# Normalising the queries with tokens on partitions, and moving a layer: one attention and feed-forward block on one core

## The chip, the cores and the metric

The kernel runs on one core of a Trainium2 chip. The metric is the device time of one execution in microseconds, the median of three runs. The engines are TensorE (PE, matmuls and 128x128 turns), VectorE (DVE), ScalarE (ACT), GpSimd (POOL) and SyncE (SP, which issues the DMAs); each has its own list of instructions and waits for the others by semaphores.

## The reference

Eight batches of 512 tokens with 256 channels go through an attention layer and a feed-forward layer. Cut to what is computed:

```python
h = layernorm(x) * (1 + ca) + sa
q, k, v, a, g = split(h @ w_in.T, 5)              # 16 heads of 16 channels
q = q * rsqrt(mean(q * q, axis=-1) + eps)         # per token and head
k = tanh(k); a = clip(sigmoid(a + 2.0), 0.6, 0.9995)
memory = scan_in_chunks_of_64(a, k * v)           # along the tokens
y = gate * (q * memory) + (1 - gate) * v          # gate = sigmoid(g)
x = x + ga * (y @ w_out.T)
h = layernorm(x) * (1 + cb) + sb
hid = silu(h @ wq_gate) * (h @ wq_up)             # ternary weights, 1024 wide
x = x + gb * (rms_norm(hid) @ wq_proj)
```

## The kernel before, in words

A batch is 512 tokens: four tiles of 128 tokens, and in the other layout, with channels on partitions, two halves of 128 channels by 512 tokens (`h` in the code). An fp32 factor is held as an fp16 high and low part (`h1_hi`, `h1_lo`), so the attention projection takes six products of 128x512 for each of its ten channel tiles, in the order A, K, V, G, Q (`ORDER`), and the feed-forward layer takes eight for each of its eight hidden tiles, four for gate and four for up.

The order of the work is written out by hand, one list for each engine, and a loop carries two batches at once: while batch b is in its attention part, batch f = b - 1 is in its feed-forward layer. A step of the loop on PE is `project(b, f)` with the turn of batch f's second normalisation inside (L1102), then `gate_up(f, m, b)` for eight m (L1181) with the query sums of batch b behind the first (L1144), then `ffn_out` (the spread of the query factors, L1154, half of the down products, L1197, the turn of batch b+1's first normalisation, the squares of the hidden layer, L1190, the other half of the down products), then `output_projection(b)` (L1164). Batches 0 and 1 stand ahead of the loop, written out; between their products PE also turns and sums the six units of ternary weights. The last batch stands behind the loop.

Four PSUM banks (`ring`) serve the projection and gate/up in turn; `turn` takes the turns, `rows` the down products. ACT takes the results out of `ring` (`evacuate`), computes `silu` (L522) and the high half of `hidden` (L528); DVE computes `hidden` (L811), its low half (L818), the recurrence and the normalisations (L707); POOL takes the square roots of the normalisations (L335), adds the second residual (L362), and computes the query factor's reciprocal root by a Newton chain of thirteen instructions of 128x64 (L342 to L352), which starts from a seed that DVE makes (L753).

The query is normalised in the layout with channels on partitions: the sums over 16 channels are products of the squared query with a selecting matrix, which put tokens on partitions; the factors are widened to 16 copies each by ACT (L517) and turned back by PE, and DVE multiplies (`query_scale`, L776) before `combine` (L784, L787).

What makes a PE instruction wait is written in its list, as in `gate_up`, which needs a bank that DVE and ACT have read two tiles before:

```python
if m >= 2:
    pe.wait_ge(silu_ok, f * NH + m - 1)
    pe.wait_ge(hid_ok, f * NH + m - 1)
```

and in `down`, which needs low halves 6, 7 and 8 at its products 1, 13 and 15:

```python
if t == 0 and m in (0, NH - 2, NH - 1):
    done = max(m + 1, NH - 2)
    pe.wait_ge(lo_ok, f * NH + done)
```

## Time and profile before

| | |
|---|---|
| median of three runs | 428.32 us (428.21 to 430.31) |
| the profiled execution | 428.16 us |
| its span | 426.4 us |
| granted TensorE clock, mean | 0.992 |
| PE busy | 393.4 us, 92% |
| DVE busy | 364.6 us, 86% |
| ACT busy | 230.6 us, 54% |
| POOL busy | 115.2 us, 27% |
| chain that ended last | PE 66%, DVE 23%, issue 7% |

Durations in the rows are those of one instruction from its start to its end; PE instructions overlap by about 0.16 us, so the distance of two starts is what one costs. The span begins with the first instruction.

### The profile page before, as it was taken

The numbers are of one execution on the slowest core, as the hardware profiler recorded it, in microseconds if no ns is written. First come the engines' busy times: TensorE is split into PE (matmuls) and PEld (weight loads), VectorE is DVE, ScalarE is ACT, GpSimd is POOL, SyncE is SP. The second block draws the span as 40 slices with busy tenths as digits, with TensorE's granted clock in tenths as the row PEclk, the third lists the DMA queues.
The fourth block names the chain that finished last, engine by engine and source line by source line (L and its number), as shares of the span: only waits on it lengthen the run. The fifth ranks groups of instructions, "written<-read, shape, count | busy, mean of one in ns | idle before, by whom it ended". The sixth has DMA issues, their size and how long they took to land.

```text
span 426.4 us, 7034 instructions
## 1 busy us (share of the span) xinstructions
PE 393.4 (92%) x2372; PEld 246.7 (58%) x2377; DVE 364.6 (86%) x814; ACT 230.6 (54%) x392; POOL 115.2 (27%) x164
## 2 busy tenths in 40 slices
PE   1888789686999999999999999999999999999996
PEld 0545455342875568555955486547755685557656
DVE  3979997879888998799888988899879967898874
ACT  1669856865428652676348732865176525770460
POOL 2041830061050504033130504060404231241300
PEclk9899999899999999999999999999999999999999
DMA  7993020000010000100010001000100001000001
GB/s 262 363 354 107 1 101 0 2 1 0 2 51 1 0 2 2 49 0 0 0 49 0 0 0 49 0 0 0 48 1 0 0 0 50 0 2 2 27 24 49
DMA packets 13553, 17.02 MB, mean 40 GB/s; under 512 B 456, under 2 KB 12256, under 8 KB 13280
## 3 DMA queue, kind: packets, MB, share of 16 engines
q1 hardware_dynamic: 13536, 16.80, 11.8%
q8 instruction: 10, 0.16, 0.2%
q14 instruction: 7, 0.06, 0.0%
HBM read 12.59 MB, written 4.21 MB: 39 GB/s over the span
## 4 chain that ended last, share of the span: by engine, by line
PE 66%; DVE 23%; issue 7%; DMA 1%; ACT 1%; POOL 1%; POOLq 0%; DVEq 0%; SPq 0%; ACTq 0%
PE ring L1122 20%; PE ring L1181 18%; PE rows L1197 8%; PE ring L1164 6%; PE ring L1190 5%; DVE hidden_all L818 3%; PE turn L1102 3%; PE rows L1144 3%; DVE wraw L811 2%; DMA recur<-in_L_attn_w_in_dram 1%; DVE stats L684 1%; DVE wout_ga L793 1%; DVE xn L707 1%; DVE ffn_g L837 1%; DVE row_peak L673 1%
## 5 line engine op out<-in xcount | busy, mean ns | idle before, releaser
L1181 PE MATMUL ring<-ffn_in,wguT 128*128 128x512 f16 x512 | 115.3, 382 | 6.7 <-DVE ffn_in L715 4.2
L1181 PEld LDWEIGHTS ring<-ffn_in,wguT 128*128 128x128 bf16 x512 | 49.9, 99 | 67.3 <-issue 7.1
L1122 PE MATMUL ring<-h_hi,win_hi 128*128 128x512 f16 x160 | 60.6, 379 | 1.7 <-issue 1.7
L1122 PE MATMUL ring<-h_hi,win_lo 128*128 128x512 f16 x160 | 60.6, 379 | 0.0
L1122 PE MATMUL ring<-h_lo,win_hi 128*128 128x512 f16 x160 | 60.6, 379 | 0.0
L1197 PE MATMUL rows<-wprojT,hidden_all 128*128 128x256 bf16 x480 | 56.4, 273 | 3.1 <-DVE hidden_all L818 3.0
L522 ACT ACTIVATE wraw<-ring,now_f 128x512 f32<-128x512 f32 x64 | 43.9, 686 | 25.6 <-PE ring L1181 25.6
L811 DVE SCALAR_TENSOR_TENSOR wraw<-ring,now_f,wraw 128x512 f32<-128x512 f32 x64 | 47.4, 741 | 7.2 <-PE ring L1181 6.5
L1197 PEld LDWEIGHTS rows<-wprojT,hidden_all 128*128 128x128 f16 x480 | 46.3, 98 | 10.5 <-DVE hidden_all L818 5.3
L818 DVE TENSOR_TENSOR hidden_all<-wraw,hidden_all 128x512 f16<-128x512 f32 x64 | 45.5, 711 | 0.2
L528 ACT ACTIVATE hidden_all<-wraw 128x512 f16<-128x512 f32 x64 | 39.9, 623 | 4.6 <-DVE wraw L811 4.6
L357 POOL TENSOR_TENSOR wraw<-wraw,half_neg 128x4 f32<-128x4 f32 x8 | 10.1, 1258 | 104.0 <-DVE wraw L827 104.0
L482 ACT ACTIVATE decay<-ring,one_col,now_p 128x512 f32<-128x512 f32 x16 | 12.3, 776 | 44.6 <-PE ring L1122 44.6
L342 POOL TENSOR_TENSOR q_rs<-seed,seed_add 128x64 int32<-128x64 int32 x8 | 5.4, 670 | 111.4 <-DVE seed L753 111.4
L335 POOL TENSOR_TENSOR rstd<-var_eps,half_neg 128x4 f32<-128x4 f32 (+1 forms) x17 | 17.7, 1041 | 56.5 <-DVE var_eps L696 56.0
L1164 PE MATMUL ring<-wout_ga,query 128*128 128x256 f32 x128 | 29.4, 382 | 1.3 <-DVE query L787 0.9
L1190 PE MATMUL ring<-hidden_all 128*128 128x256 f16 x256 | 29.3, 273 | 0.0
L1122 PEld LDWEIGHTS ring<-h_hi,win_hi 128*128 128x128 f16 x160 | 15.6, 98 | 19.5 <-issue 2.6
L459 ACT ACTIVATE h<-turn,now_h 128x512 f32<-128x512 f32 x16 | 12.4, 776 | 26.7 <-PE turn L1102 26.7
L1190 PEld LDWEIGHTS ring<-hidden_all 128*128 128x128 f16 x256 | 25.0, 98 | 3.0
L1164 PEld LDWEIGHTS ring<-wout_ga,query 128*128 128x128 f32 x128 | 23.5, 190 | 5.5 <-DVE query L787 1.7
L1122 PEld LDWEIGHTS ring<-h_hi,win_lo 128*128 128x128 f16 x160 | 15.6, 98 | 18.9
(198 smaller groups left out, 677.8 us busy)
## 6 DMA issues: line engine op xcount, KB each, us to landing
x_all<-in_L_attn_x_dram SPq DMA_DIRECT2D x8, 512.0 KB, 10.6
out_dram<-x_all SPq DMA_DIRECT2D x7, 512.0 KB, 2.9
wraw<-in_L_ffn_w_gate_up_dram SPq DMA_DIRECT2D x1, 2048.0 KB, 14.4
gates<-gate_rows_dram SPq DMA_DIRECT2D x2, 1024.0 KB, 4.7
ffn_in<-in_L_wmod_dram SPq DMA_DIRECT2D x3, 512.0 KB, 8.7
recur<-in_L_attn_w_in_dram SPq DMA_DIRECT2D x1, 1280.0 KB, 6.2
wraw<-in_L_ffn_w_proj_dram SPq DMA_DIRECT2D x1, 1024.0 KB, 10.2
wprojT<-in_L_attn_w_out_dram SPq DMA_DIRECT2D x1, 256.0 KB, 10.1
```

What stands on the lines that cost most here:

```text
L335: pool.tensor_tensor(rstd[:, k, tiles], var_eps[:, k, tiles], half_neg[:, tiles], ALU.pow).then_inc(ln_rstd[k], 1)
L522: act.activation(silu_g[:, m % 2], ring[2 * ((m + 1) % 2)][:, :], ACT.Silu, scale=now_f[:, 2 * NC:2 * NC + 1]).then_inc(silu_ok, 1)
L528: act.activation(hid_hl[:, m, :, 0], hid[:, m].rearrange("p (t c) -> p t c", c=P), ACT.Copy).then_inc(hi_ok, 1)
L811: dve.scalar_tensor_tensor(hid[:, m], ring[2 * ((m + 1) % 2) + 1][:, :], now_f[:, 2 * NC + 1:2 * NC + 2], silu_g[:, m % 2], ALU.mult, ALU. ...
L818: dve.tensor_tensor(hid_hl[:, m, :, 1], hid[:, m].rearrange("p (t c) -> p t c", c=P), hid_hl[:, m, :, 0], ALU.subtract).then_inc(lo_ok, 1)
L1102: mm = pe.transpose(turn[h][:, t * P:(t + 1) * P], src[:, t, h * P:(h + 1) * P], ident[:, :])
L1122: mm = pe.matmul(ring[n % 4][:, :], w, r[:, h, :], start=(k == 0), stop=(k == 5))
L1144: mm = pe.matmul(rows[0][:, at:at + QH], q_sq[:, h, j * P:(j + 1) * P], head_sum[:, :], start=True, stop=True)
L1164: mm = pe.matmul(ring[2 + t // 2][:, (t % 2) * D:(t % 2 + 1) * D], q_t[:, h, t * P:(t + 1) * P], wout_ga[:, h, :], start=(h == 0), stop=(h ...
L1181: mm = pe.matmul(ring[2 * ((m + 1) % 2) + which][:, :], wguT[:, h, at:at + P], r[:, h, :], start=(k == 0), stop=(k == 3))
L1190: mm = pe.matmul(ring[n][:, (t % 2) * 2 * P:(t % 2 + 1) * 2 * P], hid_hl[:, m, t, 0], hid_hl[:, m, t].rearrange("p k c -> p (k c)"), start ...
L1197: mm = pe.matmul(dst, hid_hl[:, m, t, part], wprojT[:, m, :], start=(m == 0 and part == 0), stop=(m == NH - 1 and part == 1))
```

## The change

From batch 2 on (`plain(b)`) the query is turned to the layout with tokens on partitions as it is (`query_turn`), squared by ACT out of PSUM, summed over 16 channels by DVE (`query_sum`), and normalised there (`query_normalise`); PE turns it back (`query_back`) and `combine` reads it from PSUM. The query sums, the widening and the spread remain for batches 0 and 1. POOL's chain gets a multiplication ahead of it.

The first normalisation goes from DVE to ACT (`normalise1`, four tiles at m = 3, 4, 5 and 7), with a shift that POOL computes (`inverse_std_shift`). One pass over the decay goes from DVE to ACT (`evacuate`). The output projection stands inside `ffn_out`, ahead of its last down products. `scale_ffn` of a batch stands in the next step.

Batch 0's second layer is cut: the gate and up products stay, the ternary units 4 and 5 and all of its down products come behind the projection of batch 2, and the step of batches 2 and 1 is written out ahead of the loop (`peeled`). In the list of the last batch the products behind the attention part are ordered anew.

```diff
-        XN_AT, XN_TILES = 7, 2
+        XN_AT = (3, 4, 5, 7)
...
+def inverse_std_shift(b):
+    pool.wait_ge(ln_stats[0], b + 1)
+    pool.tensor_tensor(mean_neg[:, :], meanvar[:, 0, :, 0], minus_one[:, :], ALU.mult).then_inc(ln_neg, 1)
+    inverse_std(0, b)
+    pool.wait_ge(ln_neg, b - 1)
+    pool.wait_ge(ln_rstd[0], b + 1)
+    pool.tensor_tensor(shift[:, :], mean_neg[:, :], rstd[:, 0], ALU.mult).then_inc(ln_shift, 1)
 def query_norm(b):
...
+    if plain(b):
+        pool.tensor_tensor(q_nms[:, :], q_ms[:, :], half_neg[:, 0:1].to_broadcast([P, QN]), ALU.mult).then_inc(nms_ok, 1)
+        pool.wait_ge(nms_ok, b - 1)
...
     if kind == A:
-        ins = act.activation(decay[:, h], src, ACT.Tanh, bias=one_col[:, 0:1], scale=scale)
+        act.activation(decay[:, h], src, ACT.Tanh, bias=one_col[:, 0:1], scale=scale).then_inc(tanh_ok, 1)
+        act.wait_ge(tanh_ok, b * NC + h + 1)
+        ins = act.activation(decay[:, h], decay[:, h], ACT.Identity, bias=one_col[:, 3:4], scale=0.5)
...
+    if not last:
+        inverse_std_shift(b + 1)
+    inverse_std(1, f)
     second_residual(f - 1)
-    if not last:
-        inverse_std(0, b + 1)
-    inverse_std(1, f)
     query_norm(b)
...
 query_norm(1)
-inverse_std(0, 2)
+inverse_std_shift(2)
+step(2, 1)
+with pool.Fori(3, B - 1) as i:
...
+def query_squares(b):
+    act.wait_ge(q_turned, b - 1)
+    for h in range(NC):
+        ins = act.activation(q_sq[:, h], turn[h][:, :], ACT.Square)
+    ins.then_inc(q_squared, 1)
...
+def normalise1(b, t):
+    if t == 0:
+        act.wait_ge(ln_shift, b - 1)
+    ins = act.activation(xn1[:, t], x_of(b)[:, t], ACT.Identity, bias=shift[:, t:t + 1],
+                         scale=rstd[:, 0, t:t + 1])
+    if t == NT - 1:
+        ins.then_inc(ln_xn[0], 1)
 def ffn(f, b=None, following=None, first=False):
     for m in range(NH):
         silu(f, m)
-        if first and m < 2:
-            scale_unit(4 + m, turn)
-        if first and m in SUM_AT:
-            store_unit(4 + SUM_AT.index(m))
+        if first and m - 1 in MEAN_AT:
+            scale_unit(4 + MEAN_AT.index(m - 1), turn)
         if m >= 1:
             high(f, m - 1)
         if m == QSUM_AT and b is not None:
-            query_ms(b)
-        if m == WIDEN_AT and b is not None:
+            if first:
+                query_ms(b)
+            else:
+                query_squares(b)
+        if following is not None and m in XN_AT:
+            normalise1(following, XN_AT.index(m))
+        if m == WIDEN_AT and first:
             query_widen(b)
     high(f, NH - 1)
...
+def query_sum(b):
+    dve.wait_ge(q_squared, b - 1)
+    dve.tensor_reduce(q_ms[:, :], q_sq[:, :, :].rearrange("p c (q e) -> p (c q) e", e=HD), AX.X,
+                      ALU.add).then_inc(q_summed, 1)
+def query_normalise(b):
+    dve.wait_ge(qrs_ok, b + 1)
+    for h in range(NC):
+        n = QN // NC
+        dve.tensor_tensor(q_sq[:, h].rearrange("p (q e) -> p q e", e=HD),
+                          turn[h][:, :].rearrange("p (q e) -> p q e", e=HD),
+                          q_rs[:, h * n:(h + 1) * n].unsqueeze(2).to_broadcast([P, n, HD]),
+                          ALU.mult).then_inc(q_scaled, 1)
...
+        if m == 2:
+            low(f, 0)
+        if 2 <= m <= lows:
             low(f, m - 1)
-        if following is not None and m == XN_AT:
-            normalise(0, following, xn1, range(XN_TILES))
-    low(f, NH - 1)
-    if following is not None:
-        normalise(0, following, xn1, range(XN_TILES, NT))
+    if lows == NH:
+        low(f, NH - 1)
     second_ln(f)
+    if not peeled(f):
+        scale_ffn(f - 1)
     normalise(1, f, xn2)
+    if peeled(f):
+        for u in (4, 5):
+            compare(u)
+            ternary(u)
     recurrence_prefix(b)
+    key_value(b)
     low_parts(f, h2, h2_hi, h2_lo, h2_act, h2_ok)
-    recurrence(b)
-    ffn_tiles(f, b, None if last else b + 1)
-    query_scale(b)
+    for h in range(NC):
+        memory_scan(b, h)
+    if peeled(f):
+        dve.wait_ge(gates_in[1], 16)
+        scale_ffn(0)
+    lows = NH - 2 if last else NH
+    ffn_tiles(f, b, None if last else b + 1, lows=lows)
+    query_normalise(b)
+    gate_memory(b, 1)
+    for h in range(NC):
+        gate_value(h)
     combine(b)
+    for m in range(lows, NH):
+        low(f, m)
     if not last:
         hidden_squares(f)
         low_parts(b + 1, h1, h1_hi, h1_lo, h1_act, h1_ok)
-        scale_ffn(f)
...
 key_value(1)
+low_parts(0, h2, h2_hi, h2_lo, h2_act, h2_ok)
 hidden_powers()
-low_parts(0, h2, h2_hi, h2_lo, h2_act, h2_ok)
...
+def query_turn(b):
+    pe.wait_ge(proj_read, b * NM + NM)
+    for h in range(NC):
+        for j in range(NT):
+            mm = pe.transpose(turn[h][:, j * P:(j + 1) * P], q_t[:, h, j * P:(j + 1) * P], ident[:, :])
+    mm.then_inc(q_turned, 1)
+def query_back(b):
+    for h in range(NC):
+        pe.wait_ge(q_scaled, b * NC + h + 1)
+        for j in range(NT):
+            mm = pe.transpose(turn[h][:, j * P:(j + 1) * P], q_sq[:, h, j * P:(j + 1) * P], ident[:, :])
+        mm.then_inc(qrs_ps, 1)
...
 def ffn_out(f, b):
-    query_spread(b)
     down(f, (0, 1))
-    pe.wait_ge(q_scaled, b * NC + NC)
+    query_back(b)
+    square_sums(0)
+    pe.wait_ge(y_mul, b * NC + NC)
     ln_turn1(b + 1)
-    square_sums(0)
     square_sums(1)
+    output_projection(b)
     down(f, (2, 3))
...
     gate_up(0, m, 1)
     if m == 0:
-        mean_unit(4, turn)
         query_sums(1)
-    elif m == 1:
-        pe.wait_ge(wscale_ok, 5)
-        mean_unit(5, turn)
-    elif m in SUM_AT:
-        if m == SUM_AT[0]:
-            pe.wait_ge(qms_ok, 2)
-        else:
-            pe.wait_ge(wT_ok, 5)
-        sum_unit(4 + SUM_AT.index(m))
+    if m in MEAN_AT:
+        if m == MEAN_AT[1]:
+            pe.wait_ge(wscale_ok, 5)
+        mean_unit(4 + MEAN_AT.index(m), turn)
+pe.wait_ge(wscale_ok, 6)
+query_spread(1)
+pe.wait_ge(q_scaled, 2 * NC)
+ln_turn1(2)
+pe.wait_ge(lo_ok, NH)
+square_sums(0)
+square_sums(1)
+output_projection(1)
+project(2, 1)
+pe.wait_ge(proj_read, 2 * NM + 8)
+sum_unit(5)
+pe.wait_ge(wT_ok, 5)
+first, second = range(NH // 2), range(NH // 2, NH)
+down(0, (0, 2), first)
 pe.wait_ge(wT_ok, 6)
-ffn_out(0, 1)
-output_projection(1)
+down(0, (0,), second)
+down(0, (1,))
+down(0, (2,), second)
+down(0, (3,))
+for m in range(NH):
+    gate_up(1, m, 2)
+    if m == QSUM_AT:
+        query_turn(2)
+pe.wait_ge(f_scaled, NT)
+ffn_out(1, 2)
...
 attend_and_expand(B - 1)
-query_spread(B - 1)
-down(B - 2, (0, 1))
+query_back(B - 1)
+early, rest = range(NH - 2), range(NH - 2, NH)
+down(B - 2, (0,), early)
+down(B - 2, (2,), early)
+pe.wait_ge(hid_ok, (B - 1) * NH)
+for t in (0, 2):
+    square_part(t, early)
 output_projection(B - 1)
-square_sums(0)
-square_sums(1)
+down(B - 2, (0,), rest)
+down(B - 2, (1,))
+for t in range(NT):
+    mm = square_part(t, range(NH) if t % 2 else rest)
+    if t % 2:
+        mm.then_inc(gram_ps, 1)
 for n in range(2):
     pe.wait_ge(ln_xn[1], B + n)
     turn_tokens(xn2, t2_ps, range(2 * n, 2 * n + 2))
     if n == 0:
-        down(B - 2, (2,), range(NH // 2))
-down(B - 2, (2,), range(NH // 2, NH))
-down(B - 2, (3,))
+        down(B - 2, (2,), rest)
+        down(B - 2, (3,), range(NH // 4))
+down(B - 2, (3,), range(NH // 4, NH))
```

PE, the end of a second layer (the function `ffn_out`, here in written-out steps: batch 0's before, batch 1's after; `turn` takes turns, `rows` the down products, `hidden_all` is the hidden layer, `wout_ga` the output projection's weights). Before:

```order
L1181 MATMUL ring<-ffn_in,wguT 128x512 x16
L1154 MATMUL turn<-ident,q_rs_wide 128x128 x8
L1197 MATMUL rows<-wprojT,hidden_all 128x256 x32
L1102 MATMUL turn<-ident,xn 128x128 x8
L1190 MATMUL ring<-hidden_all 128x256 x32
L1197 MATMUL rows<-wprojT,hidden_all 128x256 x32
L1164 MATMUL ring<-wout_ga,query 128x256 x8
```

After:

```order
L1296 MATMUL ring<-ffn_in,wguT 128x512 x56
L1316 MATMUL rows<-wprojT,hidden_all 128x256 x32
L1260 MATMUL turn<-ident,query 128x128 x8
L1303 MATMUL ring<-hidden_all 128x256 x16
L1199 MATMUL turn<-ident,xn 128x128 x8
L1303 MATMUL ring<-hidden_all 128x256 x16
L1279 MATMUL ring<-wout_ga,query 128x256 x8
L1316 MATMUL rows<-wprojT,hidden_all 128x256 x32
```

The turn of the queries now stands behind the first half of the down products and no longer ahead of it, and the output projection ahead of the second half.

ACT, batch 0's second layer from the fourth `silu` on; `wraw<-ring,now_f` is `silu`, `hidden_all<-wraw` the high half, `xn` the first normalisation of batch 2, `wprojT<-rows` a ternary unit going out. Before:

```order
L522 ACTIVATE wraw<-ring,now_f 128x512 [waits gate_ps]
L454 ACTIVATE wprojT<-rows 128x512 [waits wsum_ps]
L454 ACTIVATE wprojT<-rows 128x512
L528 ACTIVATE hidden_all<-wraw 128x4x128 [waits hid_ok]
L522 ACTIVATE wraw<-ring,now_f 128x512 [waits gate_ps]
L528 ACTIVATE hidden_all<-wraw 128x4x128 [waits hid_ok]
L522 ACTIVATE wraw<-ring,now_f 128x512 [waits gate_ps]
L454 ACTIVATE wprojT<-rows 128x512 [waits wsum_ps]
L454 ACTIVATE wprojT<-rows 128x512
L528 ACTIVATE hidden_all<-wraw 128x4x128 [waits hid_ok]
L522 ACTIVATE wraw<-ring,now_f 128x512 [waits gate_ps]
```

After:

```order
L564 ACTIVATE wraw<-ring,now_f 128x512 [waits gate_ps]
L476 ACTIVATE wraw<-turn 128x512 [waits wmean_ps]
L476 ACTIVATE wraw<-turn 128x512
L570 ACTIVATE hidden_all<-wraw 128x4x128 [waits hid_ok]
L577 ACTIVATE xn<-x_all,shift,rstd 128x256 [waits ln_shift]
L564 ACTIVATE wraw<-ring,now_f 128x512 [waits gate_ps]
L476 ACTIVATE wraw<-turn 128x512 [waits wmean_ps]
L476 ACTIVATE wraw<-turn 128x512
L570 ACTIVATE hidden_all<-wraw 128x4x128 [waits hid_ok]
L577 ACTIVATE xn<-x_all,shift,rstd 128x256
L564 ACTIVATE wraw<-ring,now_f 128x512 [waits gate_ps]
```

The two outgoing units have left this place; scale units and normalise tiles have come in, the first of these with a wait for POOL's shift, ahead of `silu`.

PE, behind the loop: the last attention part beside batch 6's second layer. Before:

```order
L1181 MATMUL ring<-ffn_in,wguT 128x512 x56
L1154 MATMUL turn<-ident,q_rs_wide 128x128 x8
L1197 MATMUL rows<-wprojT,hidden_all 128x256 x32
L1164 MATMUL ring<-wout_ga,query 128x256 x8
L1190 MATMUL ring<-hidden_all 128x256 x32
L1102 MATMUL turn<-ident,ffn_in 128x128 x4
L1197 MATMUL rows<-wprojT,hidden_all 128x256 x8
L1102 MATMUL turn<-ident,ffn_in 128x128 x4
```

After:

```order
L1296 MATMUL ring<-ffn_in,wguT 128x512 x56
L1260 MATMUL turn<-ident,query 128x128 x8
L1316 MATMUL rows<-wprojT,hidden_all 128x256 x24
L1303 MATMUL ring<-hidden_all 128x256 x12
L1279 MATMUL ring<-wout_ga,query 128x256 x8
L1316 MATMUL rows<-wprojT,hidden_all 128x256 x20
L1303 MATMUL ring<-hidden_all 128x256 x20
L1199 MATMUL turn<-ident,ffn_in 128x128 x4
```

The turn of the queries stands in both directly behind the gate/up products; before it was the factors that were turned, now it is the normalised queries, and the output projection comes behind 36 shorter products of both kinds.

## Rows read from the trace of the kernel before

**Rows 1.** Busy time by stage: start:end, us, busy (count) of PE, PEld, DVE, ACT, POOL, PEclk.
```profile
81.00:123.78 42.78, 36.28 (x219) 23.20 (x222) 37.36 (x82) 20.48 (x38) 12.14 (x16) 0.96 0.00 1
...
260.84:306.53 45.69, 45.20 (x278) 28.84 (x276) 40.63 (x91) 24.96 (x42) 13.00 (x18) 1.00 0.03 11
```

**Rows 2.** PE in one period: start us, us, instruction, in order of time.
```profile
276.23 1.85 PE L1144 MATMUL rows<-head_sum,query 128*128 128x8 f32 x16
277.93 12.25 PE L1181 MATMUL ring<-ffn_in,wguT 128*128 128x512 f16 x56
290.01 1.04 PE L1154 MATMUL turn<-ident,q_rs_wide 128*128 128x128 f32 x8
...
293.07 2.14 PE L1197 MATMUL rows<-wprojT,hidden_all 128*128 128x256 bf16 x18 [0.49 <-DVE hidden_all L818]
```

**Rows 3.** DVE at the end of the same layer.
```profile
288.56 0.75 DVE L811 SCALAR_TENSOR_TENSOR wraw<-ring,now_f,wraw 128x512 f32<-128x512 f32 x1
...
291.69 0.73 DVE L707 TENSOR_SCALAR xn<-x_all,meanvar,rstd 128x256 f32 x2
292.33 0.68 DVE L818 TENSOR_TENSOR hidden_all<-wraw,hidden_all 128x512 f16<-128x512 f32 x1
```

**Rows 4.** Groups of instructions by shape: xcount | busy us, mean ns | idle before.
```profile
L673 DVE TENSOR_REDUCE row_peak<-recur 128x10 f32<-128x2560 f32 x1 | 2.8, 2821 | 3.9 <-DMA recur<-in_L_attn_w_in_dram 3.9
...
L416 ACT ACTIVATE recur<-recur,row_scale 128x256 f32<-128x256 f32 x5 | 2.1, 496 | 8.1 <-DVE row_scale L676 8.1
```

**Rows 5.** ACT in the same layer, in order of time.
```profile
288.21 0.62 ACT L528 ACTIVATE hidden_all<-wraw 128x512 f16<-128x512 f32 x1
288.73 1.05 ACT L517 ACTIVATE q_rs_wide<-q_rs 128x1024 f32<-128x1024 f32 x1
289.68 0.67 ACT L522 ACTIVATE wraw<-ring,now_f 128x512 f32<-128x512 f32 x1
```

**Rows 6.** POOL: the second residual, in order of time.
```profile
258.49 2.35 POOL L362 TENSOR_TENSOR x_all<-x_all,ffn_g 128x1024 f32 x1 [2.19 <-DVE ffn_g L837]
```

**Rows 7.** DVE: the first and last instruction of ternary unit 5.
```profile
98.86 0.41 DVE L890 TENSOR_SCALAR wraw<-wraw 128x1024 bf16<-128x1024 bf16 x1
...
101.48 0.69 DVE L899 TENSOR_TENSOR hidden_all<-hidden_all 128x1024 bf16<-128x1024 bf16 x1
```

**Rows 8.** DVE's seed and POOL in batch 0's second layer.
```profile
87.80 0.20 DVE L753 TENSOR_SCALAR seed<-q_ms 128x64 int32<-128x64 int32 x1 [1.44 <-ACT q_ms L512]
...
88.07 0.67 POOL L342 TENSOR_TENSOR q_rs<-seed,seed_add 128x64 int32<-128x64 int32 x1 [18.79 <-DVE seed L753]
...
97.76 1.55 POOL L335 TENSOR_TENSOR rstd<-var_eps,half_neg 128x4 f32<-128x4 f32 x1 [1.83 <-DVE var_eps L696]
```

**Rows 9.** PE from batch 0's second layer to that of batch 1.
```profile
81.74 3.35 PE L1181 MATMUL ring<-ffn_in,wguT 128*128 128x512 f16 x8 [4.19 <-DVE ffn_in L715]
...
112.30 1.04 PE L1102 MATMUL turn<-ident,xn 128*128 128x128 f32 x8
...
137.44 1.89 PE L1181 MATMUL ring<-ffn_in,wguT 128*128 128x512 f16 x8
```

**Rows 10.** POOL: a Newton chain, two like operations, first and last.
```profile
279.15 0.67 POOL L342 TENSOR_TENSOR q_rs<-seed,seed_add 128x64 int32<-128x64 int32 x1 [13.94 <-DVE seed L753]
279.89 0.29 POOL L346 TENSOR_TENSOR nt_a<-q_rs 128x64 f32<-128x64 f32 x1
...
284.60 0.78 POOL L346 TENSOR_TENSOR nt_a<-q_rs 128x64 f32<-128x64 f32 x1
...
286.72 0.65 POOL L352 TENSOR_TENSOR q_rs<-q_rs,nt_a 128x64 f32<-128x64 f32 x1
```

**Rows 11.** PE: the last output projection and the last gate/up products.
```profile
386.99 3.89 PE L1164 MATMUL ring<-wout_ga,query 128*128 128x256 f32 x16 [0.86 <-DVE query L787]
...
398.57 14.15 PE L1181 MATMUL ring<-ffn_in,wguT 128*128 128x512 f16 x64
```

**Rows 12.** Busy time behind PE's longest wait: columns as in Rows 1.
```profile
81.50:85.20 3.70, 3.46 (x9) 1.27 (x11) 2.95 (x4) 2.27 (x4) 0.00 (x0) 0.56 0.00 0
```

99 lines of the change are left out of this document (64 added, 35 removed).

## The prediction, made blind

> **What bounds the kernel now.** I read the busy time by stage first. From the third batch on the program repeats every 45.69 us, and TensorE (PE) is busy for 45.20 of them, VectorE (DVE) for 40.63; in the stretch that holds batch 0's second layer PE is busy for 36.28 of 42.78 us only [rows 1]. So the steady periods are a list of PE work, and the opening is where PE waits. PE's list over one period says the same: from G = 274.50 (the start of the gate and up products of one batch; the eight ahead of 276.23, at 0.216 us each) they run to 290.01 with nothing but the 1.70 us of query sums in between, then comes the spread of 0.87, then 14 products of the down projection, and then the only gap, 0.66 us until 293.07, which the trace puts down to DVE's low halves [rows 2]. A product of 128x512 costs 0.216 us (56 in 12.08), one of 128x256 costs 0.11 (18 in 2.14, the last one's own length taken off), eight turns of 128x128 cost 0.87. On DVE the reader should see why the gap is there: from the last but one `hidden` at 288.56 it works without a break through gate weights, low halves and two normalise tiles to the last low half, which ends at 292.93 [rows 3].
>
> **The change in the steady period.** PE loses the sums (1.70 us) and gets a turn of the queries in their place (eight turns, 0.87): -0.83. The spread becomes the turn back, 0.87 for 0.87. Everything else is the same work in another order: the output projection moves ahead of the last down products, so that the first residual can run under 3.5 us of PE work; I cost it at nothing, since the next projection needs its two free banks only 2.6 us after it starts. The turn back no longer stands between the last gate/up product and the down products, so these now meet DVE's low halves 0.87 us earlier. Against that, DVE drops the two normalise tiles of 0.32 that stood ahead of the last low half; but this low half also waits for ScalarE's (ACT) high half, some 0.6 us behind the last `hidden`. Counted from the end of the sixth of the later seven products (G + 12.98): `hidden` at 13.2, weights, low, `hidden` at 15.1 to 15.8, low to 16.4, low to 17.05. PE is at 14.70, may start the down products when the sixth low half is in (15.2) and needs the eighth after 14 products: 0.9 us late in all, where it was 0.66. That adds 0.24, up to 0.5 if the high half is late, and below nothing it can go to -0.3 if DVE gains some of the place it has. Net -0.57 a period (bounds -1.1 and -0.3).
>
> A new wait stands ahead of the turn of the next batch's input (`y_mul`), with squares, output projection and down products queued behind it. DVE normalises the query from 17.05 to 18.25, then makes three gate passes that have moved here, to 20.05, and the two multiplications by the memory, to 21.25; PE comes to the wait at 21.7. It costs nothing, with 0.35 us to spare.
>
> Is DVE still in time? It loses one pass over the decay and four normalise tiles and gets a sum over 1024 elements that the trace does not show: its nearest row is a maximum over 2560 elements in 2.82 us [rows 4], so 1.13; the bounds are 0.7 (that of a 512-element pass) and 2.8, and at 2.8 the third `hidden` is 1.0 us behind its PE slot. I take 1.13, the same operation scaled. ACT takes over the pass over the decay (two instructions like the high half of 0.62 [rows 5], in places where it waits for PE) and four normalise tiles: the nearest row, 128x256 with a scale column, has 0.50 us, five of them in 2.1 [rows 4], so 0.42 back to back; it gives up the widening of 0.95 [rows 5] and makes its two squares later. GpSimd's (POOL) second residual, 2.35 us [rows 6], moves from beside DVE's statistics to beside its normalise of the second layer; that normalise would end some 3.8 us after the projection's start, and PE turns its result after 36 products, at 7.8, so the 2.35 fit even if DVE stands for all of them. The scaling of the down output (`scale_ffn`) goes from the end of a step into the next one, into the same place of DVE, and is in those 3.8.
>
> From one G to the next there are five such periods, between the second layers of batch 1 and 6: 5 x -0.57 = -2.85.
>
> **The opening, up to the second layer of batch 1.** Ternary units 4 and 5 leave batch 0's layer on DVE: each is five instructions, 3.3 us from 98.86 to 102.17 [rows 7]. That layer could then run at PE's pace. But its ACT list now has a normalise tile of batch 2 behind the fourth `silu`, and this one waits for the shift that POOL computes behind the whole Newton chain of batch 1. That chain starts 0.27 after the seed at 87.80 and ends 1.83 before 97.76, at 95.93: 7.9 us [rows 8]. In the changed program PE starts the layer about 0.55 earlier than 81.74 (low halves ahead of twelve small DVE instructions; then ACT's rounding is the last one in), and the seed comes at 86.8 for another 0.43 of products that stood ahead of the sums. So the chain ends at 95.0. Then come a negated mean, the power (1.0 to 1.55) and the shift, with the two small ones at 0.3 to 0.8 as their neighbours in the chain: 2.2, so 97.2 (bounds 96.6 to 98.2). Until then ACT stands, from about 92.5; behind it wait `silu` 4 to 7, DVE's `hidden`, and PE. From 97.2 ACT is the path, in the durations of [rows 5]: four tiles of 0.42, four `silu` of 0.57, five high halves of 0.52, 0.97 for a scale unit and 0.95 for the widening, 8.5 us, to 105.7. A low half 0.7 and the query scaling 1.3 later PE turns batch 2's input, at 107.75, where it did so at 112.30 [rows 9]: -4.55.
>
> Then the bill for `later`. From that turn to G of batch 1 there were 25.14 us (112.30 to 137.44) [rows 9]: turn 0.87, squares 3.49, half of the down products 3.49, projection with its turn 13.83, and the rest, 3.46, is the output projection. In the changed list the other half of the down products, 3.49, and the eight products that sum units 4 and 5, 1.73, stand on this stretch too: 30.36. So G = 138.1, +0.67 against 137.44. DVE is in time for it, by 1.8 us: behind the low halves of batch 2 (114.3) it has statistics, residual and normalise to 122.3, two ternary units to 128.9, prefix 3.8, key-value 2.4, low halves 1.2, which makes 136.3. Bounds for the opening: -3.3, if ACT is not held (the turn then waits for DVE alone, at 103.8), and +2.3, if the two small POOL operations and the power are at their longest and DVE's 1.8 us are used up.
>
> **The tail.** In the last attention batch PE has the turn back directly behind the gate/up products, at G + 14.70, and must wait for the normalised query. DVE could begin that at G + 15.8. POOL's roots are later: `silu` 1 stands behind two squares (released at G + 2.8), so `hidden` 1 ends at 5.25, the sum at 6.4, `hidden` 2 at 7.05, the seed at 7.4. The chain takes 8.2 us in a period (279.15 to 287.37) [rows 10], 0.3 to start, and 0.6 for a new multiplication ahead of it: G + 16.6. Normalise to 17.2 and 17.8, turns to 18.2, then 36 down and square products, 3.9: the output projection starts at G + 22.1; it started at 386.99, G + 21.1 (G is five periods behind 137.44, 365.89) [rows 11]. That is +1.0. Behind it the squares are finished by 20 products after the projection, where it was 32 but nothing ahead of them; DVE's sums of squares, and with them the columns for the last layer, come 0.5 later, and the last 64 gate/up products (398.57) [rows 11] move by as much. Tail +1.5; bounds +0.7 (roots in time) and +2.6 (chain 1 us longer). From there to the end nothing changes.
>
> Here a row and a rule can be weighed. In one chain the same POOL multiplication took 0.29 us and 0.78 [rows 10]. The Trainium skill (SBUF — State Buffer, Who interferes with whom) says that a DVE instruction with two SBUF inputs and a GpSimd one that reads SBUF lock each other out for a whole instruction. The rows' two lengths agree with that. By the rule the chain would shrink in the changed kernel, because the gate passes over the value leave this stretch of DVE; with the roots in time the tail is +0.7 and the sum 0.8 lower. I keep the length that the trace shows.
>
> **Sum.** +0.67 - 2.85 + 1.5 = -0.7 us. The profiled execution took 428.16 us, a span of 426.4 and 1.76 around it; it lies 0.16 under the median of 428.32. So 427.4: three terms that nearly cancel. Half a percent, 2.1 us, is about what a measurement of this kernel can tell from no change.
>
> **Rivals.**
> - *The layer of batch 0 runs at its own pace* (faster). If ACT is not held by the shift, the opening is -3.3 and the sum -4.7: 423.5. For it: DVE has 6.6 us less to do there, and PE starts sooner after a shorter pause. After 4.19 us of waiting the granted clock was 0.56 between 81.5 and 85.2 [rows 12], and eight products took 3.35 us, where they take 1.73; a start at the full clock would bring the seed 1.5 forward, and all behind it. Against it: the order of instructions puts the wait in front of `silu` 4, and no row of POOL's chain is short enough to be done by 92.5. Chance 0.27, with its part cases.
> - *POOL's chain becomes the wait of every period* (slower). The roots are in at G + 16.6, DVE asks for them at 17.05, and the wait ahead of the next turn has 0.35 to spare. So 0.8 us of delay are free, and each us behind that costs five periods, while the tail pays from the first on: a chain of 11.4 us (thirteen operations at 0.8 with gaps, 3.2 longer) gives 5 x 2.4 + 3.2 = 15.2 on top of -0.7, 442.7. The kernel is slower than before from 0.7 us longer on, and by more than half a percent from 1.15 (1.15 + 5 x 0.35 = 2.9), 430.3. For it: half of the operations are already at 0.6 to 0.8. Against it: the two chains shown take 7.9 and 8.2, under different DVE work. Chance 0.09; with the new PE waits (2.9 us ahead of the turn in the opening, 2.6 in the tail) bringing the clock down, at 1.6 us each, 0.16.
> - *PE's list is all that counts* (faster): no stall is added and the tail waits for nothing; 6 x -0.83 + 0.67 gives 423.9. Against it: the low halves end where they end. Part of the 0.27.
>
> **How the numbers follow.** Forecast 0.57, with its own range 425.4 to 429.4 (the period by 0.25 five times, the opening by 1, the tail by 0.8, not all to one side): of it 0.12 are more than 2.1 us faster, 0.43 within, 0.02 slower. Of the faster cases (0.27) 0.24 and 0.03 within; of the slower (0.16) 0.12 and 0.04 within. Together 0.36, 0.50 and 0.14. The range takes in the faster cases to 423.2 and, of the slower ones, a clock lost once or twice: 430.2.
>
> **What would show it.** Right: a period of 45.1 us with 0.9 us of wait in the first down products; ACT idle from about 92 to 97 ahead of an `xn` tile, released by POOL's shift; the turn of batch 2's input near 107.8 and G of batch 1 near 138; in the tail a PE wait of about 2.6 us ahead of the turn back, released by DVE, which was released by POOL. Wrong: `silu` 4 of batch 0 before 96; a period of 44.5 or less, or over 45.5; a turn back without a wait in the tail; a granted clock under 0.9 anywhere behind 86 us.

## Result, and the profile after

| kernel | median, us | range, us | runs | mean granted clock of the runs |
|---|---|---|---|---|
| before | 428.9 | 428.19 to 433.24, one of 1068 | 23 | 0.992 in the profiled execution (428.16 us) |
| after | 434.73 | 428.69 to 441.32 | 23 | 0.991 in the fastest, 0.952 in the slowest |

The changed kernel is 0.8% slower, ratio 1.008 (95%: 1.0053 to 1.0108). The forecast of 427.4 and its range, up to 430.2, are missed. The ratio sets aside runs that stand out; here the spread is itself the effect, so the medians are over all runs. The time goes with the clock: 428.69 us at 0.991, 430.13 at 0.988, 433 at 0.979, 435 at 0.971, 441.3 at 0.952. The profiled execution took 441.32 us, the slowest of the 23, so its trace shows more than the median loses.

First the line of the granted clock in the page of before, then the span and the same line of after. The page cuts the span into 40 slices and gives the clock of each in tenths of full speed. Behind the first three slices after has four under 9 (6, 8, 5, 7), before has one.

```profile
PEclk9899999899999999999999999999999999999999
```

```profile
span 439.6 us, 6837 instructions
...
PEclk9699699859799999999999999999999999999999
```

Then TensorE's timeline of after, the counterpart of [rows 9, 11]: start, length, instruction, how many were recorded, and in brackets the wait ahead of it and what ended the wait.

```profile
85.43 3.59 PE L1296 MATMUL ring<-ffn_in,wguT 128*128 128x512 f16 x8 [3.61 <-ACT hidden_all L466]
88.81 3.42 PE L1243 MATMUL rows<-head_sum,query 128*128 128x8 f32 x16
92.09 6.17 PE L1296 MATMUL ring<-ffn_in,wguT 128*128 128x512 f16 x16
...
115.07 1.97 PE L1199 MATMUL turn<-ident,xn 128*128 128x128 f32 x8 [2.87 <-DVE query L854]
116.83 5.79 PE L1303 MATMUL ring<-hidden_all 128*128 128x256 f16 x32
...
148.44 1.89 PE L1296 MATMUL ring<-ffn_in,wguT 128*128 128x512 f16 x8
...
376.21 1.89 PE L1296 MATMUL ring<-ffn_in,wguT 128*128 128x512 f16 x8
...
393.01 1.25 PE L1260 MATMUL turn<-ident,query 128*128 128x128 f32 x8 [1.88 <-DVE query L818]
394.10 4.45 PE L1316 MATMUL rows<-wprojT,hidden_all 128*128 128x256 bf16 x24
...
399.70 3.62 PE L1279 MATMUL ring<-wout_ga,query 128*128 128x256 f32 x16
...
411.75 14.16 PE L1296 MATMUL ring<-ffn_in,wguT 128*128 128x512 f16 x64 [1.02 <-DVE ffn_in L771]
```

The same products cost 1.6 to 1.7 times as much in three places: 16 gate/up products 6.17 us instead of 3.6, the 32 squares 5.79 instead of 3.66, 24 down products 4.45 instead of 2.78. Each place lies behind a long wait: 3.61, 2.87 and 1.88 us. The windows of these stretches (start:end, length, busy time and instructions of PE, PEld (its weight loads), DVE, ACT and POOL, then the granted clock, here 0.51, 0.51 and 0.52) say that TensorE is not waiting in them, but busy at 1.2 GHz:

```profile
85.40:97.40 12.00, 11.97 (x37) 6.56 (x38) 6.44 (x16) 4.37 (x8) 3.60 (x10) 0.51 0.00 1
...
115.10:121.30 6.20, 6.20 (x30) 4.88 (x31) 3.13 (x8) 2.79 (x4) 0.00 (x0) 0.51 0.01 3
...
394.60:397.80 3.20, 3.20 (x17) 2.33 (x16) 3.10 (x6) 0.00 (x0) 0.00 (x0) 0.52 0.01 3
```

Behind its first 30 us before has one such place, 81.5 to 85.2 us [rows 12]. By stages, from the starts of TensorE's gate/up products: up to batch 0's layer 81.74 us before and 85.43 after; from there to G of batch 1 55.70 and 63.01; the five periods 228.43 and 227.77; from the sixth G to the last gate/up products 32.70 and 35.54; the end 27.8 in both. So +3.7, +7.3, -0.7, +2.8. The first of these lies in work that the change does not touch: in after the granted clock is 0.50 from 42.6 to 49.4 us and 0.51 from 53.0 to 56.4, and the kernel before, with a fill that stands only behind this place (the second experiment), has 0.50 from 42.8 to 46.2 in its profile.

The periods should have given -2.85. TensorE and then DVE of one of them in the changed kernel (G is 285.04), the counterpart of [rows 2, 3]:

```profile
287.64 12.32 PE L1296 MATMUL ring<-ffn_in,wguT 128*128 128x512 f16 x56
300.59 1.70 PE L1316 MATMUL rows<-wprojT,hidden_all 128*128 128x256 bf16 x14 [0.63 <-DVE hidden_all L900]
302.64 2.14 PE L1316 MATMUL rows<-wprojT,hidden_all 128*128 128x256 bf16 x18 [0.35 <-DVE hidden_all L900]
```

```profile
298.34 0.75 DVE L893 SCALAR_TENSOR_TENSOR wraw<-ring,now_f,wraw 128x512 f32<-128x512 f32 x1 [0.38 <-PE ring L1296]
299.01 0.82 DVE L875 TENSOR_TENSOR wout_ga<-woutT,gates 128x512 f32<-128x512 f32 x1
299.75 0.78 DVE L900 TENSOR_TENSOR hidden_all<-wraw,hidden_all 128x512 f16<-128x512 f32 x1
300.45 0.74 DVE L893 SCALAR_TENSOR_TENSOR wraw<-ring,now_f,wraw 128x512 f32<-128x512 f32 x1
301.11 1.47 DVE L900 TENSOR_TENSOR hidden_all<-wraw,hidden_all 128x512 f16<-128x512 f32 x2
```

56 products from 287.64 last 12.08, to 299.72; the down products start 0.87 later, and their fifteenth 0.52 later than 14 products take (1.53): 1.39 us of wait, where it was 0.66.

### The profile page after: what moved, and what is told of

It reads as the page before. It is cut to its first block, busy times and chain, and to the rows that moved or that the text cites. A ratio compares the mean times of both kernels' runs of the same rounds, so it can differ in the third digit from the quotient of the medians.

```text
span 439.6 us, 6837 instructions
## 1 busy us (share of the span) xinstructions
PE 404.0 (92%) x2324; PEld 249.8 (57%) x2329; DVE 366.8 (83%) x786; ACT 243.8 (55%) x414; POOL 112.3 (26%) x184
## 4 chain that ended last, share of the span: by engine, by line
PE 77%; DVE 8%; issue 6%; ACT 5%; DMA 1%; POOL 1%; POOLq 0%; SPq 0%; DVEq 0%; ACTq 0%
PE ring L1219 23%; PE ring L1296 19%; PE rows L1316 10%; PE ring L1279 6%; PE ring L1303 6%; PE turn L1199 4%; DVE wraw L893 2%; DMA recur<-in_L_attn_w_in_dram 1%; ACT hidden_all L570 1%; PE turn L1260 1%; PE rows L1243 1%; PE rows L1171 1%; PE turn L1252 1%; DVE hidden_all L900 1%; DVE wout_ga L875 1%
## 5 line engine op out<-in xcount | busy, mean ns | idle before, releaser
L1296 PE MATMUL ring<-ffn_in,wguT 128*128 128x512 f16 x512 | 118.6, 389 | 6.1 <-ACT hidden_all L466 3.6
L1316 PE MATMUL rows<-wprojT,hidden_all 128*128 128x256 bf16 x480 | 57.8, 278 | 4.8 <-DVE hidden_all L900 4.8
L900 DVE TENSOR_TENSOR hidden_all<-wraw,hidden_all 128x512 f16<-128x512 f32 x64 | 44.2, 702 | 0.9 <-ACT hidden_all L570 0.2
L385 POOL TENSOR_TENSOR hid_rs<-hid_ms,half_neg 128x4 f32<-128x4 f32 x8 | 10.1, 1259 | 91.0 <-DVE hid_ms L909 91.0
L1303 PE MATMUL ring<-hidden_all 128*128 128x256 f16 x256 | 32.4, 284 | 0.0
L1303 PEld LDWEIGHTS ring<-hidden_all 128*128 128x128 f16 x256 | 26.2, 102 | 3.8
L1219 PEld LDWEIGHTS ring<-h_hi,win_lo 128*128 128x128 f16 x160 | 15.7, 98 | 19.1 <-issue 0.3
L1219 PEld LDWEIGHTS ring<-h_hi,win_hi 128*128 128x128 f16 x160 | 15.7, 98 | 18.9 <-issue 2.3
L368 POOL TENSOR_TENSOR q_nms<-q_ms,half_neg 128x64 f32<-128x64 f32 x6 | 4.0, 672 | 87.0 <-DVE seed L810 87.0
```

The source lines that it names most:

```text
L900: dve.tensor_tensor(hid_hl[:, m, :, 1], hid[:, m].rearrange("p (t c) -> p t c", c=P), hid_hl[:, m, :, 0], ALU.subtract).then_inc(lo_ok, 1)
L1219: mm = pe.matmul(ring[n % 4][:, :], w, r[:, h, :], start=(k == 0), stop=(k == 5))
L1296: mm = pe.matmul(ring[2 * ((m + 1) % 2) + which][:, :], wguT[:, h, at:at + P], r[:, h, :], start=(k == 0), stop=(k == 3))
L1303: mm = pe.matmul(ring[t // 2][:, (t % 2) * 2 * P:(t % 2 + 1) * 2 * P], hid_hl[:, m, t, 0], hid_hl[:, m, t].rearrange("p k c -> p (k c)"), ...
L1316: mm = pe.matmul(dst, hid_hl[:, m, t, part], wprojT[:, m, :], start=(m == 0 and part == 0), stop=(m == NH - 1 and part == 1))
```

## Experiments

Theory A: the loss is TensorE's clock, which falls behind the waits that the change makes or moves. Theory B: the order itself is late, whatever the clock. A "fill" is a product that nobody reads, written to a free bank. The kernel before, run beside each group of experiments, had medians of 428.7 to 429.2 us, so times of different groups can be compared to about half a us; the changed kernel without an edit was not run again.

**Three fills.** In the changed kernel:

```diff
+for _ in range(count):
+    pe.matmul(bank[:, :], wguT[:, 0, 0:P], wguT[:, 0, 0:S], start=True, stop=True)
...
+keep_busy(12, ring[0])      # ahead of batch 0's layer
 pe.wait_ge(wbf_ok, 12)
...
+keep_busy(9, rows[1])       # ahead of the turn of batch 2's input
 pe.wait_ge(q_scaled, 2 * NC)
...
+keep_busy(6, rows[1])       # tail
 query_back(B - 1)
```

> The changed kernel with products whose result nobody reads (128x512, 0.216 us each) put into TensorE's three long waits: 12 ahead of batch 0's second layer (wait 3.61 us), 9 ahead of the turn of batch 2's input (2.87), 6 ahead of the turn back in the tail (1.88). Theory A (the clock): the changed kernel is slow because TensorE's clock falls to half behind those waits; then the mean clock goes to 0.985 or more, batch 0's layer takes its eight first products in 1.73 us instead of 3.4, the drops at 84 to 97, 115 to 121 and 395 us are gone, and the time is 424 to 428. Theory B (the order): the opening and the tail are late because of what waits for what; then the clock may be kept, but the time stays over 431. Theory C: the clock falls at other places whatever is done in these waits; then 0.975 and 433 as before the edit.

Measured: 427.05 us (426.61 to 430.36, 12 runs), ratio to before 0.9954 (0.9927 to 0.9982). Theory A holds: adding 27 useless products makes the kernel 7.7 us faster in the median. TensorE's timeline (some of the fills are missing from the record), then the windows of the same three places, all at a clock of 1.00:

```profile
77.28 2.76 PE L1381 MATMUL ring<-wguT 128*128 128x512 bf16 x11
80.96 1.90 PE L1296 MATMUL ring<-ffn_in,wguT 128*128 128x512 f16 x8 [0.91 <-ACT hidden_all L466]
82.70 1.85 PE L1243 MATMUL rows<-head_sum,query 128*128 128x8 f32 x16
...
105.11 1.09 PE L1199 MATMUL turn<-ident,xn 128*128 128x128 f32 x8 [1.15 <-DVE query L854]
...
135.52 1.89 PE L1296 MATMUL ring<-ffn_in,wguT 128*128 128x512 f16 x8
...
363.29 1.89 PE L1296 MATMUL ring<-ffn_in,wguT 128*128 128x512 f16 x8
...
380.10 1.25 PE L1260 MATMUL turn<-ident,query 128*128 128x128 f32 x8 [0.59 <-DVE query L818]
...
385.11 3.62 PE L1279 MATMUL ring<-wout_ga,query 128*128 128x256 f32 x16
...
397.17 14.15 PE L1296 MATMUL ring<-ffn_in,wguT 128*128 128x512 f16 x64 [1.02 <-DVE ffn_in L771]
```

```profile
80.90:92.90 12.00, 10.82 (x58) 5.92 (x60) 11.05 (x32) 7.79 (x15) 6.33 (x15) 1.00 0.00 1
...
105.10:111.30 6.20, 6.19 (x49) 5.62 (x50) 4.88 (x14) 3.10 (x6) 0.54 (x1) 1.00 0.00 0
...
381.20:384.40 3.20, 3.20 (x32) 2.88 (x30) 3.10 (x7) 0.00 (x0) 0.00 (x0) 1.00 0.01 3
```

This is the changed kernel at full clock, but for its first 20 us. Against the trace of after, the four differences add up to the spans' 439.6 - 425.0: ahead of the layer 85.43 - 80.96 = 4.47, layer to turn 29.64 - 24.15 = 5.49, turn to G 33.37 - 30.41 = 2.96, tail 35.54 - 33.88 = 1.66. The first of them lies ahead of all fills, so the fills do not explain it.

**Before, with a fill.** 15 products ahead of batch 0's layer.

> The kernel before the change with 15 such products in its one long wait of this kind, 4.19 us ahead of batch 0's second layer. Theory A: the half clock between 81.5 and 85.2 us is gone, the eight first products take 1.73 instead of 3.35, the seed of batch 1's query comes 1.6 earlier and the time falls by 1 to 1.6 us, to about 427. Theory B: batch 0's layer there waits for VectorE in any case, the time stays at 428.3.

Measured: 427.71 us (426.68 to 431.11, 12 runs), ratio 0.9957 (0.9925 to 0.999); the eight first products take 1.81 us from start to start, and from the layer to G it is 54.33 us instead of 55.70. The fastest runs of the two kernels with fills are 426.68 and 426.61: at full clock the change is worth next to nothing.

**One fill of the three**, the 12 products ahead of the layer.

> The changed kernel with the 12 products ahead of batch 0's layer alone. It divides theory A by place. If the drop at the layer costs most (13.65 us at half clock in the one profile), the time falls from 434 to about 430 and the drops ahead of the turn of batch 2's input and in the tail stay, at 1.7 to 3 us each. If the waits in the turn and the tail are what counts, it stays at 432 or more. Theory B: no change, 434.

Measured: 429.42 us (426.78 to 434.53, 12 runs). So, in the medians, the layer's place costs about 5.3 of the 7.7 us, the turn and the tail 2.4; the runs are wide apart, so these shares are rough. The expected falls in the turn and the tail are missing from the profiled execution (426.78 us): the waits of 2.87 and 1.88 us stand in it without a fill, and behind them the eight turns take 1.09 us and the 24 down products 2.78, at full clock.

**Old opening.** Batch 0's layer as before, the rest as changed: `mean_unit` and `sum_unit` in the layer, then the order below on TensorE, and the other engines' lists to match:

```python
query_spread(1)
down(0, (0, 1))
pe.wait_ge(q_scaled, 2 * NC)
ln_turn1(2)
square_sums(0)
square_sums(1)
down(0, (2, 3))
output_projection(1)
...
attend_and_expand(2)
ffn_out(1, 2)
```

> The changed kernel with batch 0's second layer as it was before the change (units 4 and 5 in it, all its down products at once, then the output projection); the new treatment of the queries from batch 2 on, the output projection inside the layer and the new tail stay. Theory A: the loss is in the opening and, less, in the tail, so the time falls from 434 to 428.5 to 430.5 (opening +1 against the undisturbed changed kernel, periods -0.7, tail +1.2 and 1.7 more where the clock falls there). Rival: the new treatment of the queries itself costs, in every period; then it stays at 433 or more.

Measured: 430.04 us (429.15 to 434.46, 12 runs), as theory A had it, at a clock of 0.983 in the median of the runs, where after has 0.971. The new treatment of the queries is not what costs; the new opening is.

**Sums later.** Why does the clock stay low for 12 us behind the layer's wait in after, and in before for less than four [rows 12]? The query sums, 8 products of 8 columns that are recorded as 16, come directly behind the first eight products in after, at half clock (88.81, 3.42 us). In before a large product stands between, and the sums run at full clock; its TensorE timeline:

```profile
84.93 0.38 PE L1227 MATMUL turn<-hidden_all,block_mean 128*128 128x512 bf16 x1
85.36 1.85 PE L1144 MATMUL rows<-head_sum,query 128*128 128x8 f32 x16
```

```diff
-if m == 0:
+if m == 1:
     query_sums(1)
```

> The changed kernel with the sixteen small products of batch 1's query sums (8 columns each) behind the second pair of gate and up products instead of the first; nothing is added or left out. In the profile of the changed kernel TensorE stays at half clock for 13.65 us there, 3.4 of them under these sums, though it waits for nothing after 85.43. Theory A1: the small products are what keeps the clock down, since they come while the clock is still low; behind sixteen large ones the clock is back, the stretch at half clock shrinks to 3.4 to 7 us and the time falls by 2 to 4 us, to 430 to 432. Theory A2: the 3.61 us wait ahead of the layer alone sets how long the clock is low; then 434 as before, or later by the 1.7 us that the seed is put off.

Measured: 432.89 us (431.85 to 437.11, 10 runs), the mean clock of most runs 0.983 to 0.988 where after mostly has 0.971 to 0.979. The mean clock agrees with A1, the time only in part (0.9 above the expected): with the later seed ScalarE waits 4.35 us for POOL's shift (2.72 in the kernel with three fills), and a wait of TensorE for VectorE behind it is 1.93 us, where the kernel with three fills has 0.77. How long a fall at the layer lasts in this order the profile cannot show: in this execution the layer starts at full clock although 3.60 us of waiting stand ahead of it.

```profile
82.88 3.63 PE L1296 MATMUL ring<-ffn_in,wguT 128*128 128x512 f16 x16 [3.60 <-ACT hidden_all L466]
86.34 1.85 PE L1243 MATMUL rows<-head_sum,query 128*128 128x8 f32 x16
...
100.08 1.89 PE L1296 MATMUL ring<-ffn_in,wguT 128*128 128x512 f16 x8 [1.93 <-DVE wraw L893]
```

**Small fills.** The three fills with small products, `pe.matmul(bank[:, 0:QH], ident[:, :], head_sum[:, :])`, 24, 18 and 12 of them.

> The kernel with the three fills, but filled with small products (8 columns, like those of the query sums, 0.107 us each) for about the same time: 24, 18 and 12 of them. Theory A1 (TensorE's clock answers to how much it multiplies): small products do for it what waiting does, the clock falls as in the changed kernel without fills, and the time is 432 to 435 at a mean clock of 0.97 to 0.98. Rival (any instruction on TensorE holds the clock): 427 at 0.995, as with large products.

Measured: 438.84 us (436.77 to 441.68, 6 runs), ratio 1.0216 (1.0167 to 1.0266). Each of these fp32 products is recorded as two of 0.12 us (the 0.107 us of the plan was one of the two), so the fills were twice as long as planned and delay TensorE by some 4 us (an estimate from the starts behind the three fills: about 2 us at the layer, 1 in the turn and 1 in the tail); that part of the time is no evidence for either. The evidence is in the windows of the fills and of what follows them: TensorE is busy all through the fills, and behind each of the three the clock is low (0.53, 0.58, 0.51), as behind a wait.

```profile
79.50:85.10 5.60, 5.60 (x49) 5.58 (x50) 4.86 (x17) 5.60 (x9) 0.00 (x0) 0.97 0.00 0
85.10:88.30 3.20, 3.20 (x9) 1.26 (x10) 1.96 (x2) 0.72 (x2) 0.00 (x0) 0.53 0.00 0
107.50:111.40 3.90, 3.90 (x38) 3.90 (x37) 3.72 (x7) 1.19 (x4) 0.00 (x0) 1.00 0.02 4
111.50:114.90 3.40, 3.40 (x21) 2.73 (x21) 1.42 (x3) 1.87 (x3) 0.00 (x0) 0.58 0.00 0
...
388.70:392.00 3.30, 3.30 (x18) 2.85 (x18) 3.20 (x6) 0.00 (x0) 0.00 (x0) 0.51 0.00 0
```

The same profile limits theory A1 of the run before it. The sums stand directly behind the eight first products here too, as in after; but the fall ends with those eight, and the sums and the 16 products behind them run at full clock:

```profile
88.31 1.85 PE L1243 MATMUL rows<-head_sum,query 128*128 128x8 f32 x16
90.02 3.61 PE L1296 MATMUL ring<-ffn_in,wguT 128*128 128x512 f16 x16
```

So the order of after allows a long fall, and does not make one by itself; what ends a fall early or late is not shown.

**Gate weights early**, for the periods: `GW_AT = 0` instead of 6.

> The changed kernel with VectorE's gate weights (0.68 to 0.82 us) behind the first hidden instead of the seventh, where VectorE waits 1.25 us for TensorE anyway. If the down products of every period wait because VectorE is late at the end of the layer (two waits, 1.4 us in all in a period of 45.55), the period falls by 0.5 to 0.8 us, to 44.9, and the time by 3 to 4.5 us with the clock no different: 430 to 431. If ScalarE's high halves set that end, the period falls by 0.2 or less and the time by 1 at most.

Measured: 432.53 us (427.02 to 438.23, 12 runs), above the 430 to 431 expected; the later periods take 45.21 us (G at 323.89 and 369.11) instead of 45.58 (285.04 and 330.62). So 0.37 of the 1.39 us were this instruction, little more than half of the 0.65 expected. The profiled execution, at 432.21 us an ordinary one, has the long fall at the layer too, so that this fall is no matter of the slowest execution alone; in the tail it has none.

```profile
84.48 3.42 PE L1243 MATMUL rows<-head_sum,query 128*128 128x8 f32 x16
87.75 6.33 PE L1296 MATMUL ring<-ffn_in,wguT 128*128 128x512 f16 x16
```

**Early down products**, with the three fills and the weights early:

```diff
-down(f, (0, 1))
+down(f, (0, 2), range(NH - 2))
+down(f, (0,), range(NH - 2, NH))
+down(f, (1,))
 query_back(b)
```

> The kernel with the three fills, gate weights early, and in every period the down products of tiles 0 and 2 over the first six of eight parts (24) ahead of those that need the last two low halves. If the wait for VectorE's low halves is all that keeps the period from its list of 44.2 us, the period falls from 45.55 to 44.3 and the time from 427 to 420.5 to 422. If something behind it takes its place (POOL's roots, the wait for the multiplications by the memory, VectorE's total), the period stays at 45.0 or more and the time at 424 or more.

Measured: 423.19 us (421.63 to 425.84, 6 runs), ratio 0.9838 (0.9788 to 0.9887); the period is 44.44 (G at 273.89 and 318.33) and the trace lists no wait of TensorE in it. The median is 1.2 above the expected, the fastest runs are inside it; in the profile the clock falls twice between 42 and 57 us, where the kernel has no fill, and batch 0's layer starts at 85.39 and not at 80.96.

**Normalise tiles later**, with the three fills: `xn_at = (4, 5, 6, 7)` in batch 0's layer.

> The kernel with the three fills (427.05, so that the clock is held), with batch 2's normalise tiles on ScalarE one silu later in batch 0's layer (behind silu 4 to 7 instead of 3, 4, 5 and 7). In the kernel with the fills ScalarE stands for 2.72 us ahead of the first of them until POOL's shift is in, with silu 4 behind it. If that wait is on the path of the opening, the turn of batch 2's input comes 1 to 2 us earlier and the time falls to 425 to 426. If VectorE's list is the path there, nothing changes: 427.

Measured: 425.46 us (425.12 to 427.08, 7 runs), 1.6 under the three fills, and in the trace 22.47 us from the layer to the turn instead of 24.15: ScalarE's wait for POOL's shift was on the path of the opening. ScalarE's and POOL's timelines with the three fills alone show it:

```profile
94.25 0.60 ACT L577 ACTIVATE xn<-x_all,shift,rstd 128x256 f32<-128x256 f32 x1 [2.72 <-POOL shift L361]
```

```profile
85.63 0.67 POOL L370 TENSOR_TENSOR q_rs<-seed,seed_add 128x64 int32<-128x64 int32 x1 [16.53 <-DVE seed L831]
...
91.40 0.34 POOL L380 TENSOR_TENSOR q_rs<-q_rs,nt_a 128x64 f32<-128x64 f32 x1
...
93.91 0.30 POOL L361 TENSOR_TENSOR shift<-mean_neg,rstd 128x4 f32<-128x4 f32 x1
```

**Useful work in the waits, no fill**: `square_sums(0)` ahead of the turn of batch 2's input, the tail's early down products ahead of `query_back`, weights early.

> The changed kernel with work that it has anyway moved into the waits, and no fill: half of the squares ahead of the turn of batch 2's input (its wait of 2.87 then about 1.1), the 24 early down products of the tail ahead of the turn back (its wait of 1.88 then under 0.5), and the gate weights early as in the earlier run. Theory A: the clock no longer falls in the turn and in the tail, only at the layer; opening -1.3, periods -0.35 each, tail -1.9: 426 to 428 with the drop at the layer, 422 to 423 in runs without it. Theory B (the order alone): 434 - 5 = 429, with the clock at 0.975 as before.

Measured: 429.19 us (425.27 to 432.64, 12 runs). Theory A's 426 to 428 is missed, and 429 is the time that theory B expected, at a clock of 0.975; most runs are at 0.979 to 0.980. This run does not separate the two. In the profile the clock falls at the layer (the 16 products there take 6.03 us) and again behind a wait of 1.68 us that stays ahead of the squares; in the tail it does not fall. No run was without a fall of the clock.

**All that helped**, with fills ahead of the layer (12) and the squares (5), and of 4 and 8 products in two waits near 40 and 47 us.

> All that has helped at once: normalise tiles of batch 2 one silu later (-1.6), gate weights early and 24 down products ahead of the last low halves in every period (-6), half of the squares ahead of the turn of batch 2's input (-1.3) and the early down products ahead of the turn back in the tail (-1.1); fills ahead of batch 0's layer (12), of those squares (5) and in two waits near 40 and 47 us (4 and 8). If these add up: 416.5 to 418.5, with a clock of 0.99 or more. If they share one path: 420 or more.

Measured: 417.76 us (417.25 to 419.02, 6 runs), ratio 0.9719 (0.9677 to 0.9762). The gains add up, and this version beats before by 2.8% and the changed kernel by 3.9%; against before with its own fills (426.8, the next run) it is 2.1%. The page's clock line has no slice under 9:

```profile
PEclk9999999999999999999999999999999999999999
```

**Before, with these fills**, 15, 4 and 8.

> The kernel before the change with fills alone: 15 ahead of batch 0's layer, 4 and 8 in the two waits near 40 and 47 us that both kernels have. Theory A: with the clock held in all of them the time is that of its undisturbed runs, 426.8, with hardly a run above 428, against 428.1 to 433 without. Then the changed kernel with its fills (427.05) is no faster than the kernel before with its own: the change itself is worth 0 to 0.3 us.

Measured: 426.8 us (426.11 to 427.81, 12 runs), ratio 0.993 (0.9905 to 0.9955). The spread of before, 428.1 to 433, was the clock as well.

## Why the prediction was wrong

*The step that failed* is the price of TensorE's clock. The sum carries no fall of it beyond the one that before has; only the last clause of the second rival does, "the new PE waits (2.9 us ahead of the turn in the opening, 2.6 in the tail) bringing the clock down, at 1.6 us each". These two places came near the forecast: waits of 2.87 and 1.88 us, falls of 3.0 and 1.7 us in the profiled execution, and 2.4 together in the medians. What failed is the layer. I did not name it, since I took over its fall from before, where eight products at half clock cost 1.6 us [rows 9, 12]. In the changed kernel it cost 5.5 us in the profiled execution and about 5.3 in the medians: the clock stayed low through the small sums (3.4 us) and through 6.2 us of gate and up products behind them. Why it stays low so long is shown in part only. With a large product ahead of the sums, as in before, the fall was short; but with the sums directly behind the eight products it was long in three profiles and short in one (the small fills), so the order alone does not decide. The chance of 0.16 for that rival belonged to the forecast, and the sum should have carried these three places as terms.

*The opening*, at full clock: the turn of batch 2's input at 105.11 and G at 135.52, where I had 107.75 and 138.1. ScalarE does stand for the shift (2.72 us), but POOL's chain took 6.1 us (85.63 to 91.74), not the 7.9 of before [rows 8], and the seed came 1.4 earlier because the layer starts at full clock. The bill for `later` is right to 0.05: 30.36 predicted from the turn to G, 30.41 measured. So this term is -1.9 and not +0.67.

*The periods*, the second term that was mis-sized: -0.66 and not -2.85. The gain of 0.83 is there; the wait is 1.39 and not 0.9. Of the excess 0.37 is the gate weights in VectorE's list, which take 0.82 us there, with a low half of 0.78 behind them. In before they take 0.68:

```profile
289.22 0.68 DVE L793 TENSOR_TENSOR wout_ga<-woutT,gates 128x512 f32<-128x512 f32 x1
```

The expected "period of 45.1" became 45.43 in the first and 45.58 in the others.

*The tail*, at full clock: +1.18 where I had +1.5. POOL's chain takes 7.4 us there and not 8.2, its roots are in at G + 15.7, not 16.6, and the turn back waits for VectorE's last `hidden`, not for POOL. This is the case with the roots in time, which I had worked out by the rule of the Trainium skill (SBUF — State Buffer, Who interferes with whom) and set aside for the chain length in the trace. I had put it at +0.7 in all; it is more, since VectorE begins to normalise the query at G + 16.1 and not at 15.8, and the output projection comes 5.7 us behind that and not 5.5. It starts 0.7 later than before [rows 11]. The shorter chain of the opening agrees with that rule too: three of its thirteen instructions take 0.6 us or more, where eight did in before, and each of the three overlaps a gate pass of VectorE with two inputs in SBUF.

*The sum at full clock*: -1.9 - 0.7 + 1.2 = -1.4, that is 426.8, and 427.05 was measured with the three fills. The forecast of 427.4 was near that by luck, by errors of opposite sign, and for a clock at which none of the 23 runs of the changed kernel was.

Of the signs named for "wrong" two came in the profile of after, a period over 45.5 (45.58) and a clock under 0.9 behind 86 us. `silu` 4 was ahead of 96 only at full clock (94.75; 104.71 in after), and a turn back without a wait did not come. Three small sums of the prediction do not close, which changes nothing above: 0.5 and 0.32 of wait are 0.82 and not 0.9, -0.83 + 0.24 is -0.59 and not -0.57, and from 21.25 to 21.7 it is 0.45 and not 0.35.

## What to carry to other kernels

Before moving work, list TensorE's waits (here the clock fell behind waits of 1.7 to 3.6 us, in some executions) with what stands directly behind them, and test with a few unread products in these waits whether the clock is the cause; here they were also the cure (7.7 us for 27 products). Where a list of one engine is shortened, look for what is late next in the other engine's list, and order the consumer so that what needs the last result comes last (24 early down products: 0.8 us in every period).

## What the runs showed of the hardware

- TensorE's granted clock fell to 1.2 GHz behind waits of 1.68, 1.88, 2.87 and 3.61 us. It fell likewise behind 5.6, 3.9 and 2.7 us in which TensorE was busy without a break with products of 8 columns, while behind the fills with products of 512 columns in the same three places, which left waits of 0.6 to 1.2 us, it stayed at 1.00. The Trainium skill (TensorE: Matmul & The Clock Gate, What's actually happening) says that the clock gate is set by how busy TensorE has been of late; the falls behind waits agree with it, and in those behind small products TensorE was busy by the record.
- The same wait does not bring the clock down in every execution: behind 3.60 us it stayed at 2.4 GHz in one profile and fell behind 3.61 in another, and behind 2.87 and 1.88 us it fell in after and stayed up in the run with one fill. How long a fall lasts differs as well: the 16 products behind the sums took 6.17, 6.33 and 6.03 us in three profiles, 3.61 in the one with small fills. What decides either is in no row of these traces, and stays open.
- The same chain of thirteen POOL instructions took 6.1 us beside VectorE's work in the changed opening and 7.9 beside that of before.
